# A four-layer convolution block on 8 cores: SyncE holds the q table and all transfers behind it until the image's fourth part has landed

## The diff under test

SyncE waits for the landing of the image's fourth part (the sixth block of eight) before it issues the q table's source. All transfers behind it in SyncE's program are issued later by the same wait. Nothing else differs.

```diff
@@ SyncE's program
                     sp.dma_start(const[:, :], const_in).then_inc(const_land, 16)
                 sp.dma_start(raw_flat(n0, n1), bands_in[:, HALO * W + BANK * n0:HALO * W + BANK * n1]).then_inc(land, 16)
 
+            sp.wait_ge(raw_land[3], 16)
             at = N_BASIS + N_QTOEP // 2
             sp.dma_start(region(0, at), qtoep_in[:, 0:at]).then_inc(qtoep_land, 16)
             sp.dma_start(xs[:, 0:HALO * W], bands_in[:, 0:HALO * W]).then_inc(raw_above, 16)
             sp.dma_start(region(at, N_QTOEP // 2), qtoep_in[:, at:]).then_inc(qtoep_rest, 16)
             sp.dma_start(data[:, :], data_in).then_inc(data_land, 16)
             sp.dma_start(xs[:, (HALO + GR) * W:], bands_in[:, (HALO + GR) * W:]).then_inc(raw_below, 16)
             sp.dma_start(region(kt_at, N_KTOEP), ktoep_in).then_inc(ktoep_land, 16)
             for h, m in enumerate(MKV):
                 sp.dma_start(tvv[0:m, h].rearrange("p c m -> p (c m)"), vtab_in[sum(MKV[:h]):sum(MKV[:h + 1])]).then_inc(vtab_land, 16)
```

## What the kernel has to compute

```python
def _gn(v, G=32, eps=1e-05):          # group norm: 32 groups, so one for each channel of an image
    ...
def _L0_conv_ref(x, q_w, q_dw, kv_w, kv_dw, ln_w, ln_b, proj_w, proj_b):
    q = conv2d(conv2d(x, q_w, 0), q_dw, 1, groups=c)
    kv = conv2d(conv2d(x, kv_w, 0), kv_dw, 3, groups=2 * c)
    k, v = (kv[:, :c], kv[:, c:])
    of = jnp.fft.fft2(patchify(q, 8)) * jnp.fft.fft2(patchify(k, 8))
    out = unpatchify(jnp.fft.ifft2(of).real)
    ...                                # layer norm over the channels
    return conv2d(out * v, proj_w, 0) + proj_b[None, :, None, None]

# x: (8, 32, 128, 128) float32
x = x + _L0_conv_ref(_gn(x), ...)
x = x + _L1_conv_ref(_gn(x), ...)      # 3x3 convolutions, a sampled transform, a gate
x = x + _L2_conv_ref(_gn(x), ...)      # two 3x3 convolutions and an edge term
x = x + _L3_conv_ref(_gn(x), ...)      # two 3x3 convolutions, weights summed over 10 experts
return x
```

## The kernel as it stood

| what | value |
|---|---|
| time, median of 3 runs | 322.9 us (322.48 to 325.35) |
| the profiled execution's own time | 323.81 us |
| its span on the slowest core (core 3) | 321.8 us |
| spans of the 8 cores | 317.7 to 321.8 us |
| granted clock, mean: core 1 and core 3 / the other six | 0.994, 0.995 / 0.999 to 1.000 |
| TensorE busy | 302.6 us (94%) |
| VectorE, ScalarE, GpSimd busy | 189.6, 140.6, 110.6 us |
| DMA, 10 to 12, 12 to 14, 14 to 16 us | 276, 287, 360 GB/s, engines busy 0.95 or more of the time |
| TensorE's granted clock, 14 to 16, 16 to 18, 18 to 20 us | 0.80, 0.50, 0.85 |
| warm-up matmuls of TensorE (L534) | 1.46 to 12.9 us |
| normalization of the first layer (ScalarE, VectorE, GpSimd) starts | 16.35, 16.35, 16.43 us |
| first window matmul (L595) / k table (L570) / first patch convolution (L635) | 20.45 / 33.47 / 41.44 us |

### Profiler output for the unedited kernel

How to read it: one execution, slowest core, us unless ns; L and a number is a source line. 1 busy time by engine, 2 the same in 40 slices (tenths; PEclk the granted TensorE clock), 3 DMA queues, 4 the chain that set the end, 5 groups by cost and what they waited for, 6 DMA issues and landing times.

```text
span 321.8 us, 9441 instructions; the slowest of 8 cores (317.7 to 321.8 us)
## 1 busy us (share of the span) xinstructions
PE 302.6 (94%) x4116; PEld 193.7 (60%) x4116; DVE 189.6 (59%) x363; ACT 140.6 (44%) x260; POOL 110.6 (34%) x148
## 2 busy tenths in 40 slices
PE   8799989899969997899979999999999999999996
PEld 3499989799669893568854433334433345433443
DVE  2550566233696667887113927976899599820355
ACT  1066158778557572467342043300775300675100
POOL 2091077474933347365000032000810474720000
PEclk9989999999999999999999999999999999999999
DMA  6999403743450008202520002720025300044323
GB/s 172 307 339 284 123 2 105 197 124 104 110 148 6 2 4 291 57 4 53 129 67 2 2 0 50 169 55 0 3 68 136 69 0 2 2 104 109 73 117 131
DMA packets 11208, 29.94 MB, mean 93 GB/s; under 512 B 1856, under 2 KB 3392, under 8 KB 10592
## 3 DMA queue, kind: packets, MB, share of 16 engines
q1 hardware_dynamic: 11120, 29.22, 33.4%
q0 software_dynamic: 48, 0.13, 0.1%
HBM read 12.92 MB, written 2.10 MB: 47 GB/s over the span
## 4 chain that ended last, share of the span: by engine, by line
PE 77%; DVE 5%; issue 5%; DMA 4%; POOL 3%; ACT 3%; SPq 1%; POOLq 0%; DVEq 0%
PE ps L720 39%; PE ps L635 8%; PE ps L735 6%; PE ps L595 5%; PE ps L606 4%; DMA xs<-x_bands 3%; PE ps L570 2%; PE ps L555 2%; DMA arena<-arena 1%; PE ps L659 1%; PE ps L651 1%; PE ps L852 1%; PE ps L891 1%; PE ps L646 1%; PE ps L709 1%
## 5 line engine op out<-in xcount | busy, mean ns | idle before, releaser
L720 PE MATMUL ps<-arena 128*32 128x512 f32 (+3 forms) x840 | 84.4, 557 | 2.5 <-DMA arena<-arena 2.4
L720 PEld LDWEIGHTS ps<-arena 128*32 128x32 f32 x840 | 33.1, 108 | 51.4 <-issue 48.5
L720 PE MATMUL ps<-arena,l3w 128*32 128x512 f32 (+3 forms) x432 | 41.6, 545 | 0.2 <-DVE arena L1181 0.2
L936 ACT ACTIVATE arena<-xs,small 128x512 f32<-128x512 f32 (+2 forms) x27 | 18.1, 755 | 45.7 <-DVE small L1171 45.7
L635 PE MATMUL ps<-arena,tk 128*64 128x64 f32 x512 | 33.1, 223 | 4.9 <-issue 2.7
L635 PEld LDWEIGHTS ps<-arena,tk 128*64 128x64 f32 x512 | 31.3, 138 | 6.6 <-issue 5.9
L965 ACT ACTIVATE arena<-ps 64x512 f32<-64x512 f32 (+1 forms) x40 | 23.5, 588 | 22.4 <-PE ps L635 22.0
L635 PE MATMUL ps<-arena,tv 128*64 128x64 f32 x512 | 33.2, 223 | 0.0
L720 PEld LDWEIGHTS ps<-arena,l3w 128*32 128x32 f32 x432 | 18.8, 108 | 23.5 <-issue 23.2
L635 PEld LDWEIGHTS ps<-arena,tv 128*64 128x64 f32 x512 | 31.3, 138 | 1.1 <-issue 1.1
L1205 DVE TENSOR_TENSOR arena<-ps,arena 64x256 f32<-64x256 f32 x32 | 13.5, 422 | 19.4 <-ACT arena L965 19.0
(11 more groups left out here) (147 smaller groups left out, 491.0 us busy)
## 6 DMA issues: line engine op xcount, KB each, us to landing
arena<-arena SPq DMA_DIRECT2D x48, 132.0 KB, 2.4
arena<-arena SPq DMA_DIRECT2D x10, 288.0 KB, 4.8
arena<-arena SPq DMA_DIRECT2D x10, 287.0 KB, 5.0
arena<-k_toeplitz SPq DMA_DIRECT2D x1, 2048.0 KB, 15.6
tv<-v_table SPq DMA_DIRECT2D x2, 1024.0 KB, 20.0
xs<-x_rows SPq DMA_DIRECT2D x8, 256.0 KB, 3.1
arena<-arena SPq DMA_DIRECT2D x16, 119.0 KB, 2.3
out<-xs SPq DMA_DIRECT2D x3, 512.0 KB, 2.8
```

The lines of the kernel that those rows point to most:

```text
L720: last = nc.tensor.matmul(ps[C * r:C * (r + 1), n if bank is None else bank, W * q.start:W * q.stop], w[:, r, dx, :], buf[:, q0 + q.start: ...
L936: nc.scalar.activation(nin[0][:, q0:q1, LEFT:LEFT + W], xq[:, q0:q1, :], ACT.Identity, bias=nmr, scale=rstd).then_inc(nin_a, 1)
```

## Expected

TensorE was taken to bound the kernel nearly throughout, waiting for the image at the start. Group norm 0 to -0.5 us and q-table wait 0 to +0.5 us left 322.9; the forecast was 323.0 us, range 321.6 to 324.8.

## On the chip

Change in run time: +0.52%.

The changed kernel took 325.44 us (median of 20 runs); beside it, in the same comparison, the kernel before took 324.0 us. The ratio is 1.0052, with a 95% interval of 1.0028 to 1.0075: slower by half a per cent, about 1.7 us. The ratio leaves out one execution of each kernel (354.58 and 364.28 us) in which the chip ran in a second, slower state; the two medians have them in. The result lies within 1%, as the chances had it, but the range of 321.6 to 324.8 us did not hold it. The kernel before was itself 1.1 us above the 322.9 us (median of 3 runs) that the forecast started from.

What follows compares the result with a forecast made beforehand.

Steps and rivals of the forecast that it cites:

- the chances: Whole kernel: faster by over 1% 0.05, within 1% 0.87, slower by over 1% 0.08.
- TensorE bounds the kernel: Nearly throughout; at the start TensorE waits for the image, last part landed at 13.37 us, then runs back to back from 15.21.
- The q table is issued about 5.5 us later: SyncE's issue moves from 4.87 us to about 10.2 to 10.7, and everything behind it some 5.5 us later.
- Transfers are served nearly in order: DMA at the start: holding the q table and what follows lands the image only 0 to 0.5 us earlier.
- the group norm's term: Group-norm matmul at the start, before at 14.82 us: an earlier image changes the time by 0 to -0.5 us.
- The q table lands at 14.6 to 15.1 us: Before the q-table matmuls: landing against first use at 15.21 us, adding a q-table wait of 0 to +0.5 us.
- the gap in the DMA engines' work: After the image's last parts: their bytes end at about 11.3 us, the q table's first bytes follow at about 11.5.
- Its rest lands near 17.1 us: The q table's rest, issued 1.44 us behind, lands near 17.1 us and is wanted at 17.8.
- more slack: Later held transfers: the weights, the k table and the v table have more slack than the q table; no size given.
- The strongest way to a slower end: Held transfers start from an empty queue, land at 16.2 us; TensorE starts 1 us later at half clock: about 325 us.

## Looking back

### Why the prediction was wrong

**The main cause.** The changed kernel is 0.52% slower because the q table's source, held back, lands too late on one core of each pair, and the slowest core sets the time. SyncE issues its first half at 10.0 to 10.3 us on those four cores, in place of 4.6 to 4.9; it lands at 15.2 to 16.1 us and the other half at 17.7 to 18.7, and TensorE, done with the group-norm matmul by about 14.4, waits 1.3 to 2.5 us for the two. Little of it is given back: the slowest core's q-table matmuls start at 16.04 us in place of 15.21, its first patch convolution at 42.19 in place of 41.44, and its span is 322.4 us in place of 321.8. Over 28 executions of the kernel before, the later core of each pair ended at 320.5 us on average and the earlier one at 318.9; over 19 of the changed kernel, at 322.35 and 318.7. The slowest core went from 321.65 to 323.67 us. (The two sets come from different comparisons, in which the kernel before took 323.54 and 323.84 us on average, so 0.3 us of this may not be the change's.) With the q table issued unheld and only what follows it held, the ratio to before was 0.9987 (0.9963 to 1.0011); with the q table and all behind it held until the image's last part it was 1.0117 (1.0073 to 1.0162).

**"TensorE bounds the kernel, and at the start it waits for the image."** Right for before: on the slowest core the last part landed at 13.37 us and TensorE stood 1.8 us for the statistics.

**"The q table is issued about 5.5 us later, at 10.2 to 10.7 us, with all that is behind it."** Nearly right: 9.2 to 10.3 us, 4.7 to 6.2 us later on each core.

**"Transfers are served nearly in order, so holding the later ones gives the image 0 to 0.5 us."** In the profiled executions VectorE was through with the statistics at 13.0 us on average over the cores before (12.8 in another execution of that kernel) and at 12.6 after. The mean gain is in that range. The core that was last with them gained more (14.3 before, 12.9 after), and on the slowest core the group-norm matmul started 1.3 us earlier, at 13.56 in place of 14.82; but there the q table was what TensorE waited for then. So the group norm's term, put at 0 to -0.5 us, was larger on that core and yet worth nothing. The Trainium skill, "DMA: Bandwidth & Descriptors", section "Queues, rings and completion order", says that each DMA engine consumes the descriptors of one ring in order; the trace agrees, with a q table that landed 1.2 us behind the last part before the change, issued 0.8 us behind it.

**"The q table lands at 14.6 to 15.1 us, just ahead of its first use, and TensorE's wait for it is 0 to 0.5 us."** This is the step that failed: on the late cores it landed at 15.2 to 16.1 us and the wait was 1.3 to 2.5 us. Two things in it were wrong. The first is the gap in the DMA engines' work: it was put at 0.2 us, since the engines were thought to be still at the image's last parts when the q table's first bytes follow. On core 0 they were busy 32% of the time from 11 to 12 us, so about 0.7 us was idle there. The second, and the larger, was not in the sum at all: the other core of the pair. The four cores whose fourth part landed first issued at 9.2 to 9.5 us and had the q table 3.8 to 4.2 us later; the four behind them issued 0.5 to 1.1 us later and needed 5.2 to 5.8 us. From 12 to 13 us core 0 moved 82 GB/s with its DMA engines busy, its partner 384. When, in one execution, every core held the rows above and everything behind them until its q table's first half had landed, the later cores had that half after 3.5 to 3.7 us. So about 2 us of the landing time came from the transfers queued behind the two q tables. That it was mainly the partner's is argued from the rate of 82 GB/s and not shown by a run of its own, since the late core's own were held back as well. The average landing of the first half over the eight cores, 14.6 us, lies in the forecast range, but the forecast was for the slowest core, and the kernel is as slow as its late cores.

**"Its rest lands near 17.1 us and is wanted at 17.8."** This failed too, on the same cores: the other half landed at 17.7 to 18.7 us there. On core 3 it ended the last wait: the second group of q-table matmuls started at 18.41 us, when it had landed, and would have been ready at about 18.1.

**The range.** The forecast started from 322.9 us for the kernel before, the median of 3 runs; beside the changed kernel it took 324.0. From 322.9 the measured 0.52% gives 324.6 us, just inside the range of 321.6 to 324.8. So that the range missed is in part this start; that a loss clear of noise came, where 0.1 us had been forecast, is the wait for the q table.

The Trainium skill, "Trainium Architecture — The Big Picture", section "The hierarchy (trn2)", says that cores 0 and 1, 2 and 3, and so on share one HBM stack. The pairs in which one core leads and the other lags are these pairs in the traces here. That the partner's transfers held the late core's back in this memory is not shown by any run here.

**"The weights, the k table and the v table have more slack."** Right for the late cores, with one exception elsewhere: on core 5 the weights landed at 18.75 us and TensorE waited 0.7 us for them. The k and v tables cost nothing that can be measured: with them held and the q table not, the ratio was 0.9987.

**"The strongest way to a slower end: it lands at 16.2 us, TensorE starts 1 us later, and the time is about 325 us."** In its times this is what happened on the late cores (15.2 to 16.1 us, TensorE 0.8 us later on the slowest, its rest late as well). Its reason was only a part of it, as a start from engines without work took 3.5 to 3.7 us once the queued transfers were gone, and that its 325 us is so near the measured 325.44 is partly luck: it meant 2 us over 322.9, and 1.7 us over 324.0 was measured. I gave it too little room: the upper bound of 324.8 lay below it.

**The clock.** It has a share in the loss, behind the late landing. Core 0 had its q-table matmuls at the 1.2 GHz level after the wait (5.15 us in place of 3.57), as two cores of before had. Over the 28 and 19 executions, the later core of a pair had a mean granted clock of 0.9951 before and 0.9915 after. Later cores that ran at the same mean clock can be compared (1 core before and 9 after ran lower than these levels):

| later cores of the pairs, mean granted clock | before | after | difference |
|---|---|---|---|
| 0.997 to 1.000 | 319.6 us (30) | 320.8 us (8) | 1.2 us |
| 0.992 to 0.996 | 320.6 us (67) | 321.6 us (28) | 0.9 us |
| 0.987 to 0.991 | 321.7 us (14) | 322.8 us (31) | 1.1 us |

So of the 1.8 us that the later cores lost, about 1 us is the later start itself, and some 0.8 us goes with more time at the 1.2 GHz level; this is an estimate, given the 0.3 us between the two sets. With the q table issued unheld and only what follows it held, both were back: 0.9948 and 320.4 us. With a longer warm-up (13 calls in place of 11) the later cores' clock was 0.9957 and the ratio still 1.0041 (1.0014 to 1.0068), but that warm-up also delayed TensorE. A half-clock stretch near 120 us, on 5 of 8 cores after and on none in the first profile of before, does not need the change: another execution of the kernel before had it on 7 cores. Whether the change makes it more frequent is open.

### What to carry to other kernels

Before a transfer is held back, look on every core at when its data is wanted: here the margin was 0.6 us on the slowest core (landed at 14.6 us, wanted at 15.2), and a hold of some 5.5 us used that up and more, on the cores that were already behind. Work the landing out for the core that gets its go-ahead last, with its partner's whole backlog ahead of it, and not for the average core. Here a hold that covered only what is wanted later cost nothing: the kernel that held the weights, the rows below and the k and v tables alone ran as fast as before, and no faster.

### What the runs showed of the hardware that was not expected

- Two cores of a pair do not share the bandwidth evenly over a microsecond. From 12 to 13 us core 1 moved 384 GB/s and core 0, whose DMA engines were busy throughout, 82; cores 2 and 3 moved 382 and 85. Before the change, with all transfers issued ahead, core 0 and core 1 moved 257 and 261 GB/s in the same microsecond. A lead of 1.1 us at the issue became one of 2.7 us at the landing.
- One and the same kernel had a stretch at the 1.2 GHz level near 120 us on none of its 8 cores in one execution and on 7 of 8 in another, behind a gap of 2.6 us without matmuls; the first execution had gaps as long (core 7, 119.47 to 122.07 us) and kept the full clock. A single profile says little on how often such a stretch comes.
